# First-half turns and logits placed behind the last attention, a new memory order, and four experts' weights placed behind the row loads

## The diff under test

The tiles get a new order in on-chip memory, so that the biases `be` and the weights `we` of the experts lie over tiles that are dead sooner (`raw0` becomes a tile beside `raw1`, and the last states `kv_last` move). SyncE loads the biases first, then experts 0 to 3, and waits for less before experts 2 and 3; the weights of experts 4 to 7 (before: 6 and 7) are loaded behind the first seven loads of rows. GpSimd adds the last squares too, so that `rms(1)` on TensorE has four products where it had eight. On TensorE the turns of the first half's tiles, their logits and places stand behind or between the last attention steps and the second half's output products in a new order, and the turns of the tiles 6 and 7 stand ahead of `place(4)`. ScalarE and VectorE follow this order: on VectorE `choose(0)` stands behind the last gating, `choose(1)` behind `x2(5)`, and `group_norm(2)` ahead of `x2(6)`.

```diff
@@ -102,15 +102,16 @@
 
 
         early = here()
-        wh1, wl1 = (sb(n, [P, HC, WCOLS], F32R) for n in ("wh1", "wl1"))
         xh = sb("xh", [P, HC, TOKENS], F32R)
         xl = sb("xl", [P, HC, TOKENS], F32R)
-        at_raw1 = here()
+        wh1, wl1 = (sb(n, [P, HC, WCOLS], F32R) for n in ("wh1", "wl1"))
+        qT0, kT0, gT0, qdT0 = (sb(n, [P, TOKENS]) for n in ("qT0", "kT0", "gT0", "qdT0"))
+        raw0 = sb("raw0", [P, HC, WCOLS])
         raw1 = sb("raw1", [P, HC, WCOLS])
-        qT0, kT0, gT0, qdT0 = (sb(n, [P, TOKENS]) for n in ("qT0", "kT0", "gT0", "qdT0"))
+        at_last = here() - 8 * HD
         qT1, kT1, gT1, qdT1 = (sb(n, [P, TOKENS]) for n in ("qT1", "kT1", "gT1", "qdT1"))
         v = sb("v", [P, TILES, 2 * HD])
-        raw0, wh0, wl0 = (sb(n, [P, HC, WCOLS], dt) for n, dt in (("raw0", F32), ("wh0", F32R), ("wl0", F32R)))
+        wh0, wl0 = (sb(n, [P, HC, WCOLS], F32R) for n in ("wh0", "wl0"))
         gh = [sb(f"gh{j}", [P, TOKENS], F32R) for j in range(2)]
         gl = [sb(f"gl{j}", [P, TOKENS], F32R) for j in range(2)]
         raw, wh, wl = [raw0, raw1], [wh0, wh1], [wl0, wl1]
@@ -170,10 +171,9 @@
         alike = [sb(f"alike{j}", [P, SLOT_TILES]) for j in range(2)]
         after = [sb(f"after{j}", [P, SLOT_TILES], I32) for j in range(2)]
 
-        at_bias = early + 8 * EXPERTS * HC * HID
-        we = over("we", [P, EXPERTS, 2, HC * HID], early, F32R)
-        be = over("be", [P, EXPERTS, HID], at_bias)
-        kv_last = [over(f"kv_last{j}", [P, HD], at_raw1 + 4 * HD * j) for j in range(2)]
+        be = over("be", [P, EXPERTS, HID], early)
+        we = over("we", [P, EXPERTS, 2, HC * HID], early + 4 * EXPERTS * HID, F32R)
+        kv_last = [over(f"kv_last{j}", [P, HD], at_last + 4 * HD * j) for j in range(2)]
         xT = [over("xT0", [P, HC, P], at_sq), over("xT1", [P, HC, P], at_gt)]
         gxh, gxl = ([over(f"{n}{j}", [P, HC, P], at_x + (2 * j + k) * 4 * HC * P, F32R) for j in range(2)]
                     for k, n in enumerate(("gxh", "gxl")))
@@ -277,7 +277,7 @@
         SEQ = [(h, s) for k in range(2) for h in (GA, GB) for s in range(k * G1, (k + 1) * G1)]
         SEQ_KV = [(h, s) for h, s in SEQ if s < KVN]
         PRE = 2
-        LATE = 6
+        LATE = 4
         ps_y = [ps_proj[0], ps_proj[1], ps_proj[0], ps_proj[1], ps_vo, ps_proj[0], ps_t, ps_kv]
 
         def chunk(h, s):
@@ -361,21 +361,19 @@
 
             sp.wait_ge(proj_done, BANKS * HEADS)
             sp.wait_ge(piece_sent, 32 * HEADS)
-            expert(2)
-            sp.wait_ge(y_done, PAIRED)
-            expert(0)
-            expert(1)
-            for t in range(G1):
-                store(t)
-            sp.wait_ge(o_done, 2 * HEADS)
-            sp.wait_ge(gt_ready, 2 * HEADS)
-            for e in range(3, LATE):
-                expert(e)
-            for t in range(G1, TILES):
-                store(t)
-            sp.wait_ge(y_last, TILES)
             sp.dma_start(be[:, :, :].rearrange("p e h -> p (e h)"),
                          b_exp.broadcast_to([P, EXPERTS * HID])).then_inc(be_in, 16)
+            expert(0)
+            sp.wait_ge(y_done, PAIRED)
+            expert(1)
+            store(0)
+            store(1)
+            sp.wait_ge(o_done, half(GA, 1) + 1)
+            sp.wait_ge(gt_ready, half(GA, 1) + 1)
+            for e in range(2, LATE):
+                expert(e)
+            for t in range(2, TILES):
+                store(t)
 
             sp.wait_ge(plan_ready, 2)
             places = [nc.sync.value_load(slot_tile[0:1, n:n + 1], min_val=0, max_val=DUMMY + DUMMIES - 1)
@@ -383,6 +381,9 @@
             sp.wait_ge(scattered, 16 * TILES * TOP_K)
             for n in range(AHEAD):
                 sp.dma_start(rows[n][:, :], slots_at[places[n]]).then_inc(rows_in[n], 16)
+            sp.wait_ge(o_done, 2 * HEADS)
+            sp.wait_ge(gt_ready, 2 * HEADS)
+            sp.wait_ge(y_last, TILES)
             for e in range(LATE, EXPERTS):
                 expert(e)
             for e in range(EXPERTS):
@@ -491,6 +492,7 @@
             last_decayed(1)
             last_squares(GB, 0)
             last_squares(GA, 1)
+            last_squares(GB, 1)
 
             pool.wait_ge(ids_made, 1)
             pool.wait_ge(blanked, 16 * (DUMMY + 2 * DUMMIES))
@@ -721,22 +723,25 @@
             last_squares(GA, 1)
             last_gated(GA, 1)
             keys(GB, 4)
+            keys(GB, 5)
+            roots(pairs[1], PRE + 3)
+            keys(GB, 6)
             turned(0)
             turned(1)
-            roots(pairs[1], PRE + 3)
-            keys(GB, 5)
+            last_squares(GB, 1)
+            last_gated(GB, 1)
             x2_norm(1)
-            keys(GB, 6)
+            roots(second_half, PRE + 4)
             turned(2)
             turned(3)
-            last_squares(GB, 1)
-            last_gated(GB, 1)
-            roots(second_half, PRE + 4)
-            for m in range(2, GROUPS):
-                roots(pairs[m], PRE + 3 + m)
-                x2_norm(m)
-                for t in range(m * G2, (m + 1) * G2):
-                    turned(t)
+            roots(pairs[2], PRE + 5)
+            x2_norm(2)
+            roots(pairs[3], PRE + 6)
+            turned(4)
+            turned(5)
+            x2_norm(3)
+            turned(6)
+            turned(7)
 
             def gathered_hi(n):
 
@@ -1113,20 +1118,20 @@
             group_norm(1)
             state(GB, 5)
             weighted(GB, 6)
-            choose(0)
             state(GB, 6)
             weighted(GB, 7)
-            place(0)
             last_gated(GB, 1)
             last_gated_lo(GB, 1)
-            choose(1)
+            choose(0)
             rms(1)
             x2(4)
-            place(1)
+            place(0)
             x2(5)
             group_var(2)
+            choose(1)
+            group_norm(2)
             x2(6)
-            group_norm(2)
+            place(1)
             x2(7)
             group_var(3)
             group_norm(3)
@@ -1369,13 +1374,11 @@
 
                 pe.wait_ge(zeroed, 2)
                 pe.wait_ge(gt_ready, half(GB, k) + 1)
-                pe.wait_ge(sq_added, half(GB, k) + 1 - k)
+                pe.wait_ge(sq_added, half(GB, k) + 1)
                 for i in range(G1):
                     t = k * G1 + i
-                    spot = ps_o[k][:, 2 * i:2 * i + 2]
-                    last = nc.tensor.matmul(spot, sqacc[:, t * P:(t + 1) * P], ones[:, :], start=True, stop=k == 0)
-                    if k:
-                        last = nc.tensor.matmul(spot, sq[k][:, i * P:(i + 1) * P], ones[:, :], start=False, stop=True)
+                    last = nc.tensor.matmul(ps_o[k][:, 2 * i:2 * i + 2], sqacc[:, t * P:(t + 1) * P], ones[:, :],
+                                            start=True, stop=True)
                 last.then_inc(rms_done, 1)
 
             def turn_x2(t):
@@ -1490,42 +1493,44 @@
             attended(GA, 7)
             new_tile(3)
             scores(GB, 4)
-            turn_x2(0)
+            base_tile(4)
             attended(GB, 4)
             scores(GB, 5)
-            base_tile(4)
+            base_tile(5)
+            attended(GB, 5)
+            scores(GB, 6)
+            turn_x2(0)
+            attended(GB, 6)
+            scores(GB, 7)
             turn_x2(1)
-            attended(GB, 5)
+            attended(GB, 7)
             logits(0)
             logits(1)
-            scores(GB, 6)
-            base_tile(5)
-            attended(GB, 6)
-            scores(GB, 7)
-            turn_x2(2)
-            attended(GB, 7)
             base_tile(6)
+            rms(1)
+            new_tile(4)
             place(0)
             place(1)
+            new_tile(5)
+            turn_x2(2)
+            base_tile(7)
+            new_tile(6)
             turn_x2(3)
-            base_tile(7)
             logits(2)
             logits(3)
-            rms(1)
-            new_tile(4)
-            new_tile(5)
+            new_tile(7)
+            turn_x2(4)
             place(2)
             place(3)
-            new_tile(6)
-            new_tile(7)
-            for m in range(2, GROUPS):
-                turn_x2(2 * m)
-                turn_x2(2 * m + 1)
-                logits(2 * m)
-                logits(2 * m + 1)
-                if m == 2:
-                    place(4)
-                    place(5)
+            turn_x2(5)
+            logits(4)
+            logits(5)
+            turn_x2(6)
+            turn_x2(7)
+            place(4)
+            place(5)
+            logits(6)
+            logits(7)
             place(6)
             place(7)
             totals()
```

## The computation

```python
# attention, per head, in blocks of the sequence
qkv = silu(layernorm(x) @ qkv_w.T)
scores = einsum(q, k) * diag_decay
out = scores @ v + (q * q_decay) @ kv
kv = kv * block_decay + (k * k_decay).T @ v
# over all 32 * 128 features of a token
normed = norm_w * attn * rsqrt(mean(attn * attn) + EPS)
x = x + (sigmoid(layernorm(x) @ gate_w.T) * normed) @ out_w.T
# experts
n = layernorm(x)
top_idx = top_k(n @ W_gate + b_gate, 2)
y = relu(einsum(n, W_e) + b_e)
x = x + mean of y over the two experts in top_idx
```

## Baseline

| What | Value |
| --- | --- |
| median of 3 runs | 1309.03 us (1308.92 to 1310.48) |
| the profiled execution's own time | 1307.87 us |
| its span | 1306.0 us |
| TensorE matmul busy | 1244.5 us (95%) |
| VectorE busy | 501.0 us (38%) |
| ScalarE busy | 444.5 us (34%) |
| GpSimd busy | 286.4 us (22%) |
| DMA, over the span | 131.74 MB, 101 GB/s |
| chain that ended last | TensorE 90%, DMA 4%, VectorE 3%, issue 1%, SyncE's queue 1% |

### Its profile

One profiled execution on the slowest core, in us unless ns is written; L12 is line 12 of the kernel. 1 busy time (PEld: TensorE's weight loads), 2 busy tenths in 40 slices (PEclk: granted clock), 3 DMA queues, 4 the chain that ended last, 5 costly groups with the idle time before them and its releaser, 6 DMA issues.

```text
span 1306.0 us, 21802 instructions
## 1 busy us (share of the span) xinstructions
PE 1244.5 (95%) x7332; PEld 1086.0 (83%) x7332; DVE 501.0 (38%) x1053; ACT 444.5 (34%) x914; POOL 286.4 (22%) x221
## 2 busy tenths in 40 slices
PE   5999999999999999999999999999999999983985
PEld 4898888989898988888888989898888888863764
DVE  6233334343434333333434343433333343572332
ACT  3333333333333333333333333333333333331222
POOL 3221122122122211111212212221121121222243
PEclk9999999999999999999999999999999999995998
DMA  8222221122222222222112222222222211289886
GB/s 284 86 86 85 85 73 62 56 80 84 84 84 84 84 68 84 84 84 78 60 55 77 84 84 84 84 84 68 84 84 84 77 62 62 96 269 357 216 151 92
DMA packets 53794, 131.74 MB, mean 101 GB/s; under 512 B 6592, under 2 KB 10816, under 8 KB 49408
## 3 DMA queue, kind: packets, MB, share of 16 engines
q1 hardware_dynamic: 49056, 120.78, 28.4%
q0 software_dynamic: 4704, 10.52, 4.4%
HBM read 83.13 MB, written 48.15 MB: 101 GB/s over the span
## 4 chain that ended last, share of the span: by engine, by line
PE 90%; DMA 4%; DVE 3%; issue 1%; SPq 1%; ACT 0%; POOL 0%; POOLq 0%; DVEq 0%; ACTq 0%
PE ps_proj L1154 14%; PE ps_proj L1156 14%; PE ps_proj L1155 14%; PE ps_vo L1156 9%; PE ps_vo L1154 9%; PE ps_vo L1155 9%; PE ps_o L1221 4%; PE ps_s L1180 4%; PE ps_o L1226 4%; PE ps_kv L1216 4%; PE ps_t L1178 2%; DMA out<-relu,rows 1%; DMA out<-sq,rows 1%; DMA xs<-x 1%; DMA slots_at<-yacc,slots 1%
## 5 line engine op out<-in xcount | busy, mean ns | idle before, releaser
L1154 PE MATMUL ps_proj<-xl,wh 128*128 128x512 f32 x768 | 324.3, 422 | 1.9 <-DVE xl L806 1.9
L1156 PE MATMUL ps_proj<-xh,wl 128*128 128x512 f32 x768 | 302.7, 394 | 0.0
L1155 PE MATMUL ps_proj<-xh,wh 128*128 128x512 f32 x768 | 300.3, 391 | 0.0
L572 ACT ACTIVATE kn<-ps_t,cst 128x128 f32<-128x128 f32 x210 | 77.1, 367 | 431.5 <-PE ps_t L1178 431.5
L847 DVE TENSOR_TENSOR pm<-ps_s,cst 128x128 f32<-128x128 f32 x240 | 69.9, 291 | 338.4 <-PE ps_s L1180 338.4
L448 POOL TENSOR_TENSOR qdT<-qT,cst 128x512 f32<-128x512 f32 x62 | 94.6, 1525 | 383.8 <-ACT qT L604 203.0
L1156 PEld LDWEIGHTS ps_proj<-xh,wl 128*128 128x128 f32 x768 | 144.5, 188 | 33.9
L1154 PEld LDWEIGHTS ps_proj<-xl,wh 128*128 128x128 f32 x768 | 145.6, 190 | 24.0 <-DVE xl L806 2.8
L1155 PEld LDWEIGHTS ps_proj<-xh,wh 128*128 128x128 f32 x768 | 145.8, 190 | 22.7
L1154 PE MATMUL ps_vo<-wl,xh 128*128 128x256 f32 x512 | 154.5, 302 | 0.0
L436 POOL TENSOR_TENSOR sqacc<-sqacc,sq 128x512 f32<-128x512 f32 x59 | 76.4, 1295 | 329.3 <-ACT sq L557 329.3
(11 more groups left out here) (200 smaller groups left out, 1909.0 us busy)
## 6 DMA issues: line engine op xcount, KB each, us to landing
raw<-weights SPq DMA_DIRECT2D x33, 1280.0 KB, 6.9
slots_at<-blank SPq DMA_DIRECT2D x64, 258.0 KB, 7.2
piece<-experts SPq DMA_DIRECT2D x32, 256.0 KB, 3.0
pieces_hi<-piece_hi SPq DMA_DIRECT2D x32, 256.0 KB, 2.0
pieces_lo<-piece_lo SPq DMA_DIRECT2D x32, 256.0 KB, 2.0
we<-pieces_hi SPq DMA_DIRECT2D x8, 1024.0 KB, 9.7
we<-pieces_lo SPq DMA_DIRECT2D x8, 1024.0 KB, 12.9
rows<-slots_at SPq DMA_DIRECT2D x23, 258.0 KB, 3.6
```

Source lines behind the costliest of these rows:

```text
L572: nc.scalar.activation(kn_sb[:, :], ps_t[:, 0:HD], ACT.Copy, scale=cst[prev][:, KD:KD + 1]).then_inc(kn_ready, 1)
L1154: nc.tensor.matmul(ps, stat[0], mov[1], start=first, stop=False)
L1155: nc.tensor.matmul(ps, stat[0], mov[0], start=False, stop=False)
L1156: return nc.tensor.matmul(ps, stat[1], mov[0], start=False, stop=last)
```

## Timing with the edit

About level: a run takes 0.21% more time than it did.

The changed kernel takes 1312.13 us (median of 16 runs, 1308.76 to 1315.46) where the kernel before takes 1309.07 us (16 runs): 1.0021 times as long, 95% interval 1.0012 to 1.0031. It is a little slower. The profiled execution took 1311.1 us with a span of 1309.1 us (before 1307.87 and 1306.0).

A forecast was written before the change was run, and what follows sets the result against it. TensorE never waits up to about 1135 us; routing, scatter and the start of the expert tiles, held by SyncE's late issues, can move. 1309 - 3 - 4.3 + 10 gives 1311.7, forecast as 1312 us, range 1303 to 1318.

The forecast's parts named there:

- 3 us gained in the routing: Routing stretch up to the last choice: second-half sums come 4 to 6 us sooner, partly given back; 3 us gained.
- 4.3 us gained at the scatter: Scatter of token rows: its last piece lands in 4 us instead of 8.32 us; row loads start some 7 us sooner.
- 10 us lost ahead of the experts: Start of the expert tiles: eight late weight loads need about 14 us to issue, where four took 4.05; 10 us lost.
- some 3 MB wait: SyncE's issue of late loads: some 3 MB can wait under way before issues stall, at 383 GB/s.
- 14 us for the eight issues: SyncE ahead of the first expert product: eight weight loads behind seven row loads need about 14 us to issue.
- Two experts fewer: Ahead of the scatter: with two experts fewer and biases long loaded, the last piece takes 4 us.
- the last two turns no longer stand between the third choice and the last logits: Routing on TensorE: the last two turns move out from between third choice and last logits, 1.81 us.
- The tiles as one block: Expert tiles: they run some 80 us almost without a gap and shift as a block with their first tile.
- The strongest other way: SyncE's issues, free of scatter traffic, take 8 us, scatter lands in 3 us: about 1305 us; chance of faster 0.33.
- Only the issue?: First expert tile: weight signals stand behind every late load's issue in SyncE's queue; 10 us lost there.

## Afterwards

### Why the prediction was right

The forecast was slightly slower, 1312 us, by a sum of three terms: 3 us gained in the routing, 4.3 us gained at the scatter, 10 us lost ahead of the experts. 1312.13 us was measured. The direction and the mechanism were right. Measured, the routing gained 2.0 us, the scatter 4.7 us, and the issues lost 11.9 us, which together would have made the kernel 5.2 us slower; the tiles behind them, taken as one block, gave 2.1 us back. That the time agrees to a fraction of a microsecond is therefore partly luck.

**Main cause.** Two more experts, 4 MB, are loaded behind the first row loads, and the first expert product waits until SyncE has issued all late loads. The eight issues took 15.92 us where four had taken 4.05 us: 11.9 us lost, against the 10 us forecast. With the weights of experts 4 and 5 loaded ahead of the scatter again and everything else of the change kept, the kernel took 1299.33 us; with those two loaded late and nothing else of the change, it took 1315.83 us against 1309.64 us. Both isolate the late loads: they cost 12.8 us in the new order, and 6.2 us in the old one, where the rows in return came 4.7 us sooner. Everything else of the change is worth 10.3 us together (1309.64 to 1299.33 us).

The forecast had let some 3 MB wait and put 14 us for the eight issues. By an estimate from the changed kernel's traffic (201 GB/s from 1195.5 to 1199.0 us, 366 GB/s up to 1215.2 us) some 6.6 of the 10.2 MB of seven row tiles and eight weight loads had moved when the last issue ended, which leaves some 3.6 MB. The 3 MB were thus near. But 14 us come out of the weights alone (8.4 less 3 MB at 383 GB/s); the 1.8 MB of row tiles ahead of them are left out.

**The scatter.** Forecast: the last piece lands 4.3 us sooner. Measured from the last choice to the first row load: 15.7 us before, 11.0 us after, 4.7 us sooner. But the reason given was half wrong. "Two experts fewer" ahead of the scatter is one way to it, and gave 11.0 us alone in the old order; but with all six experts ahead in the new order it was 11.0 us as well. There experts 4 and 5 are issued from 1155 us on, where the last three of the six had been issued from 1162 us on, and the biases at 1131 instead of 1183 us; which of the two does it was not separated. 11.0 us is also a floor that the forecast had not seen: SyncE then waits for no scatter any more, but reads the seven tile numbers (from 1190.72 us on in the changed kernel), and issues the rows when that is done. So in the new order the late place of the two experts bought nothing at the row loads; that accounts for 4.7 of the 6.6 us by which it costs more there.

**The routing.** Forecast: 3 us gained at the last choice, 1.8 us of it because the last two turns no longer stand between the third choice and the last logits. Measured: 1186.48 to 1184.49 us, 2.0 us. The turns gave what was expected: from the start of the third pair's logits to the start of the last pair's it takes 7.36 us before (1175.65 to 1183.01 us) and 5.68 us after (1175.36 to 1181.04 us). The rest gave only 0.3 us, although the second half's first product starts 6.1 us sooner (1158.23 instead of 1164.33 us). Part of what is missing is TensorE's clock: from 1150 to 1170 us 0.91 of it was granted in the changed kernel's profiled execution and 1.00 in that of the kernel before. In the changed kernel with nothing altered but the place of the signals behind the row loads, the profiled execution had 1.00 there, and the last choice began at 1182.72 us, 3.8 us sooner than before. So the forecast's 3 us lie between two executions of one order. The rest of the head start goes into the first half's turns, logits and places and a base product, which now stand between the second half's products (the last of these starts only 1.0 us sooner, at 1169.01 instead of 1170.03 us), and into TensorE's waits for ScalarE ahead of the third pair's logits, 4.4 us instead of 3.3 us. The half clock of the last logits is no part of it: their 16 products took 3.45 us before and 3.43 us after.

**The tiles as one block.** Forecast: they shift with their first tile. The first product came 5.25 us later (11.87 lost in issue, 6.70 gained at the row loads, 0.08 in the steps between), the end of the profile only 3.1 us later. TensorE's tiles did shift as a block: their last product starts 4.95 us later (1292.24 and 1297.19 us). The missing 2 us show in the output adds, of which the last starts only 3.0 us later. GpSimd's 16th and 17th add in the kernel before (start us, us, idle time before in brackets):

```profile
1272.29 1.55 POOL L517 DMA_INDIRECT out<-relu,rows  x1 [1.62 <-DMA out<-sq,rows]
1279.98 1.55 POOL L517 DMA_INDIRECT out<-sq,rows  x1 [6.14 <-DMA out<-relu,rows]
```

The same two in the changed kernel:

```profile
1278.05 1.55 POOL L519 DMA_INDIRECT out<-relu,rows  x1 [1.62 <-ACT relu L761]
1283.76 1.55 POOL L519 DMA_INDIRECT out<-sq,rows  x1 [4.16 <-ACT sq L761]
```

The 17th waits for the 16th to land (the bracket of the last line names ScalarE, but the chain that ended last shows that add on its way for 4.80 us and then the 17th), which took 6.8 us before and 4.8 us after. So the 17th starts 7.69 us after the 16th in the kernel before and 5.71 us in the changed one; the five other variants that were run have 5.8 to 7.0 us at this place. That the shift shrinks there is read from the traces. That it carries the whole 2 us to the end is not shown: in the kernel before, the chain that ended last runs through TensorE's products at this place and not through these adds. Why the add of the kernel before landed late in that execution stays open.

**The strongest other way.** The forecast's strongest way to a faster kernel was that the eight issues, free of the scatter's traffic, might take 8 us instead of 14. They took 15.9 us: the scatter was gone by then, and the loads filled the way by themselves, at 366 GB/s.

**Only the issue?** The forecast put the whole loss on the signals that stand behind the issues. With those signals given first, the first product came at 1199.18 instead of 1215.23 us, so that wait was real; but the kernel still took 1307.02 us: the eighth row tile is loaded only when the late weights have landed, and TensorE waited 13.96 us for it. With that load moved ahead of the wait for the weights too, it took 1305.74 us, because the tile then landed late behind the 8 MB (13.62 us). The wait ahead of the first tile had hidden this second cost: in the changed kernel the last of the 8 MB landed at 1226.7 us, 11.5 us after the first product, when TensorE still had row tiles that were loaded ahead, and its waits for rows were 4.2 us in all.

The Trainium skill, DMA: Bandwidth & Descriptors, section "Issuing engines are not separate DMA queues", says that the time a sequencer takes to start a transfer is "usually small relative to the DMA itself". Here it is not small: the eighth load took 4.63 us to issue and the eight together 15.92 us, while a load of 1 MB landed within 8.5 to 16.3 us of its issue. The Trainium skill, on the same page, section "Queues, rings and completion order", says that an engine takes descriptors in the order of their ring; the row tile that landed 13.62 us after its issue, behind 8 MB of weights from the same queue, agrees with it but does not prove it.

### What to carry to other kernels

A load that is not needed yet is not free behind one that is: everything that its issuing engine does after it, signals and small urgent loads too, waited here once a few MB were under way. Put bulk loads where the queue has room and nothing urgent follows, here 40 us sooner, while the attention still runs. And when a move frees one path, look first whether that path then ends at another floor: here the row loads came 11.0 us after the last choice whether the two experts were loaded behind them or, in the new order, ahead.

### What the runs showed that had not been expected

- The issue time is not set by the load's size. In the changed kernel loads of one size, 1 MB, took 0.40, 0.82, 0.82, 2.09, 3.23, 2.50, 1.13 and 4.63 us to issue. That it follows what is already under way is read from this order and was not tested by itself.
- TensorE's clock fell to half in the middle of work without gaps, at times that differ between executions. From 1150 to 1170 us the granted clock was 1.00 in the kernel before, 0.91 in the changed one and 0.83 in the kernel before with the signals given ahead of its late loads, with TensorE busy for 18.8, 19.3 and 18.4 of the 20 us. In the last of these the final choice came 4.2 us later than in the kernel before; by an estimate 3.4 us of that are the 0.17 of 20 us that the clock lacked. Two of the second half's first products in the changed kernel:

```profile
1158.86 0.63 PE L1161 MATMUL ps_vo<-wh,gl 128*128 128x512 f32 x1
1159.29 0.63 PE L1159 MATMUL ps_vo<-wl,gh 128*128 128x512 f32 x1
```

The same products of the changed kernel with the signals given ahead of the late loads, where the granted clock was 1.00:

```profile
1158.55 0.39 PE L1164 MATMUL ps_vo<-wh,gl 128*128 128x512 f32 x1
1158.77 0.40 PE L1162 MATMUL ps_vo<-wl,gh 128*128 128x512 f32 x1
```

Their starts are 0.43 us apart at 1.2 GHz and 0.22 us at 2.4 GHz. TensorE had not been idle ahead of them: the first logits, a base product and the sums of squares follow each other without a gap from 1154.77 us on. What made the clock fall in one execution and not in the other stays open. Some 2 to 4 us between single executions of this kernel can come from it, so small differences are best read from medians.
